# Moving row maxima and row scores behind the expert gating, and four groups of copies from VectorE to ScalarE

**Profile.** How to read it: one execution, slowest core, us unless ns; L and a number is a source line. 1 busy time by engine, 2 the same in 40 slices (tenths; PEclk the granted TensorE clock), 3 DMA queues, 4 the chain that set the end, 5 groups by cost and what they waited for, 6 DMA issues and landing times.

```text
span 474.8 us, 14063 instructions
## 1 busy us (share of the span) xinstructions
PE 396.5 (84%) x5356; PEld 291.3 (61%) x5356; DVE 334.5 (70%) x1122; ACT 174.5 (37%) x378; POOL 111.6 (24%) x182
## 2 busy tenths in 40 slices
PE   3277797798899889988998899889988998895577
PEld 2146461576587658765876577757775776485466
DVE  4935137677887788778877876789677967767463
ACT  1111340272338223823472337234633352433023
POOL 4600021012151215121522141224122401140204
PEclk9656799799999999999999989999999999978569
DMA  3750039106100510052005200440033000000000
GB/s 140 184 144 3 0 39 202 28 5 65 37 14 3 68 35 4 9 58 41 1 12 53 47 0 12 39 61 0 12 38 40 0 14 3 2 1 11 2 0 12
DMA packets 25251, 17.09 MB, mean 36 GB/s; under 512 B 2944, under 2 KB 23936, under 8 KB 25216
## 3 DMA queue, kind: packets, MB, share of 16 engines
q1 hardware_dynamic: 22176, 12.96, 16.3%
q10 hardware_dynamic: 3040, 3.67, 3.9%
HBM read 9.02 MB, written 1.05 MB: 21 GB/s over the span
## 4 chain that ended last, share of the span: by engine, by line
issue 33%; PE 27%; DVE 23%; POOL 9%; ACT 2%; SPq 2%; DMA 1%; DVEq 1%; POOLq 0%; ACTq 0%
POOL l_rs_s L392 4%; PE A L730 4%; PE A L727 4%; PE O L749 3%; DVE l_xn_s L1116 2%; DVE inter L1362 2%; DVE ga L1356 2%; SPq L300 2%; PE M L834 2%; DVE mx L1141 2%; POOL inter L421 1%; PE F L908 1%; POOL l_ve_s L389 1%; PE M L997 1%; PE F L876 1%
## 5 line engine op out<-in xcount | busy, mean ns | idle before, releaser
L421 POOL TENSOR_TENSOR inter<-inter,cbs 128x256 f32<-128x256 f32 x64 | 44.9, 729 | 102.3 <-ACT cbs L569 89.7
L389 POOL TENSOR_TENSOR l_ve_s<-l_mv_s,eps 128x2 f32<-128x2 f32 x32 | 6.3, 197 | 179.9 <-DVE l_mv_s L1111 179.9
L495 ACT ACTIVATE PT<-A 128x512 f32<-128x512 f32 x64 | 37.3, 595 | 18.8 <-PE A L730 17.3
L908 PE MATMUL F<-md_s,inter 128*128 128x128 f32 x288 | 42.6, 283 | 0.5 <-POOL inter L421 0.5
L1141 DVE TENSOR_REDUCE mx<-A 128x4 f32<-128x384 f32 x64 | 35.3, 552 | 9.8 <-PE A L707 9.4
L908 PEld LDWEIGHTS F<-md_s,inter 128*128 128x128 f32 x288 | 38.2, 194 | 4.5 <-POOL inter L421 2.2
L1116 DVE TENSOR_SCALAR l_xn_s<-x_s,l_mv_s,l_rs_s 128x128 f32<-128x128 f32 x64 | 25.0, 432 | 17.9 <-POOL l_rs_s L392 17.9
L834 PE MATMUL M<-PG,AT 128*128 128x128 f32 x256 | 36.8, 285 | 0.0
L561 ACT ACTIVATE gth<-M 128x256 f32<-128x256 f32 x48 | 18.4, 383 | 43.8 <-PE M L877 43.8
L702 PE MATMUL A<-mask_s,identb 128*128 128x384 bf16 x64 | 23.0, 360 | 12.7 <-DVE mx L1141 8.6
L876 PE MATMUL M<-x4T,mg_s 128*128 128x256 f32 x96 | 33.2, 429 | 0.2 <-DVE inter L1362 0.2
(11 more groups left out here) (241 smaller groups left out, 864.5 us busy)
## 6 DMA issues: line engine op xcount, KB each, us to landing
Q<-parts_s SPq DMA_DIRECT2D x40, 64.0 KB
K<-parts_s SPq DMA_DIRECT2D x40, 64.0 KB
x_s<-in_x SPq DMA_DIRECT2D x8, 128.0 KB, 2.2
ctxT_s<-in_ctxT SPq DMA_DIRECT2D x8, 128.0 KB, 2.2
ctx_all<-in_ctxT SPq DMA_DIRECT2D x1, 1024.0 KB, 9.3
ctxn<-in_ctx SPq DMA_DIRECT2D x8, 128.0 KB, 2.2
out<-y SPq DMA_DIRECT2D x8, 128.0 KB, 1.9
mg_s<-in_mg SPq DMA_DIRECT2D x1, 576.0 KB, 6.7
```

The source lines that it names most:

```text
L421: pool.tensor_tensor(inter[:, c, :], inter[:, c, :], cbs[:, c % 4, :], ALU.mult)\
L495: nc.scalar.activation(PT[:, n % 2, 8 * (k % 2):8 * (k % 2) + 8, :].rearrange("p h q -> p (h q)"), A[k % 2][:, :], ACT.Exp).then_inc(sem[" ...
L908: last = pe.matmul(Y[:, P * t:P * t + P], inter[:, c, P * t:P * t + P], md[:, c, :], start=(c == 0 and t == 0), stop=(c == MC - 1), skip_g ...
```

**Old kernel.**

| what | value |
|---|---|
| median of 3 runs (lowest, highest) | 480.87 us (477.0, 481.67) |
| the profiled execution's own time | 476.49 us |
| its span | 474.8 us |
| mean granted clock of TensorE | 0.921 of full speed |
| busy: TensorE matmul, VectorE, ScalarE, GpSimd | 396.5, 334.5, 174.5, 111.6 us |
| share of the chain that ended last: issue, TensorE, VectorE, GpSimd, ScalarE | 33%, 27%, 23%, 9%, 2% |

**Computes.**

```python
x = x + sliding_window_attention(layernorm(x), ctx)   # 16 heads of 8, window 64, softmax     (norm l1)
x = x + ffn(layernorm(x))      # act_quant -> ternary w1 -> depthwise conv -> silu
                               #   -> act_quant -> ternary w2                                 (norm l2)
x = x + linear_attention(layernorm(x), ctx)           # (q k^T / 8) v, no softmax             (norm l3)
x = x + moe(layernorm(x))      # 16 experts of 64 and a shared one of 128                     (norm l4)

def act_quant(x):
    scale = 127.0 / clip(max(abs(x), axis=-1), 1e-5)
    return clip(round(x * scale), -128, 127) / scale

def moe(x):
    scores = sigmoid(x @ gate_kernel) + gate_bias
    # of 4 groups of 4 experts keep the 2 with the largest sum of their top 2; of those the top 4 experts
    weights = 2.5 * top4 / sum(top4)
    inter = silu(x @ w_gate[e]) * (x @ w_up[e])       # all experts are computed densely
    return sum_e(combine[:, e] * (inter @ w_down[e])) + shared(x)
```

**Patch.**

- TensorE, expert stage: the eight units of row scores are spread anew among the `gate_up`, `combine` and `down` products. Two units instead of four stand ahead of `turn_weights`, and the transpose of the maxima (`max_rows`) stands behind `down` 7 instead of ahead of it.
- VectorE: `row_max` 0 and 1 leave the gating chain and follow it; the small operations of the first quantisation (`ffn_quant`) move into the chain. The maxima stand between `gate` and `gate_by_up` of chunks 3 to 8, the last two behind them.
- ScalarE takes over the copies of the values (`values_in`), the copy of M (`mix_out`) and the scaling of the first quantisation (`ffn_scale1`); VectorE keeps its rounding, in one operation.
- TensorE, ahead of the expert stage: `values_proj` stands before `turn3`, and `gram_values` 0 before `attend`.
- GpSimd: the second residual waits until the l3 normalisation has been applied.

```diff
@@ GpSimd
             def residual2(b):
                 have(pool, "x2", b)
+                have(pool, "l3_xn", b)
                 have(pool, "x3", b - 1)
@@ ScalarE
+            def ffn_scale1(b):
+                have(act, "q1_s", b)
+                have(act, "q1_int", b - 1)
+                for t in range(T):
+                    nc.scalar.activation(big1[:, t, :], xn["l2"][:, t, :], ACT.Copy, scale=s1[:, t:t + 1])\
+                        .then_inc(sem["q1_big"], 1)
+
+            def values_in(b):
+                have(act, "v_ps", b)
+                have(act, "pv_ps", b - 1)
+                src = A[0][:, :].rearrange("p (w h d) -> p w h d", h=HG, d=D0)
+                dst = V[:, :, :, :, :].rearrange("p n g h c -> p (n g) (h c)")
+                for h in range(HG):
+                    nc.scalar.activation(dst[:, :, (HG * D0 + D0) * h:(HG * D0 + D0) * h + D0], src[:, :, h, :], ACT.Copy)\
+                        .then_inc(sem["v_sb"], 1)
+
+            def mix_out(b):
+                have(act, "m_ps", b)
+                have(act, "a_ps", b - 1)
+                nc.scalar.activation(M[:, :], MB[0][:, 0:P], ACT.Copy).then_inc(sem["m_sb"], 1)
...
-            def moe(b):
+            def moe(b, quant):
...
                 for c in range(AHEAD, MC):
                     experts(b, c)
+                    if c == AHEAD and quant is not None:
+                        ffn_scale1(quant)
...
                 if stage2:
+                    mix_out(t - 1)
                     attend(t - 1)
+                if nxt:
+                    values_in(t + 1)
@@ TensorE, def experts(b, rows)
+                gate_up(b, 2)
                 scores(0)
-                gate_up(b, 2)
+                gate_up(b, 3)
                 scores(1)
-                gate_up(b, 3)
-                scores(2)
                 gate_up(b, 4)
-                scores(3)
                 turn_weights(b)
                 gate_up(b, 5)
                 combine(b, 0)
                 combine(b, 1)
-                scores(4)
+                scores(2)
                 gate_up(b, 6)
+                scores(3)
                 down(b, 0)
                 combine(b, 2)
-                scores(5)
+                gate_up(b, 7)
+                scores(4)
                 down(b, 1)
-                gate_up(b, 7)
                 down(b, 2)
                 combine(b, 3)
+                gate_up(b, 8)
+                scores(5)
                 down(b, 3)
                 scores(6)
-                gate_up(b, 8)
                 down(b, 4)
                 scores(7)
                 down(b, 5)
                 down(b, 6)
+                down(b, 7)
                 if rows is not None:
                     max_rows(rows)
-                down(b, 7)
                 down(b, 8)
@@ TensorE, def iteration
                     mix(t - 1, 12, H1)
-                    turn3(t - 1)
                 if nxt:
                     values_proj(t + 1)
                 if stage2:
+                    turn3(t - 1)
+                if stage1:
+                    gram_values(t, 0)
+                if stage2:
                     attend(t - 1)
                 if stage1:
-                    gram_values(t, 0)
                     gram_values(t, 1)
@@ VectorE, def ffn_quant(b), its end
                 v.tensor_scalar(s1[:, :], rc1[:, :], 127.0, None, ALU.mult).then_inc(sem["q1_s"], 1)
-                have(dve, "q1_s", b)
-                for t in range(T):
-                    v.tensor_scalar(big1[:, t, :], xn["l2"][:, t, :], s1[:, t:t + 1], MAGIC, ALU.mult, ALU.add)\
-                        .then_inc(sem["q1_big"], 1)
+
+            def ffn_round1(b):
                 have(dve, "q1_big", b)
                 have(dve, "q1T_ps", b - 1)
-                v.tensor_scalar(int1[:, :, :], big1[:, :, :], MAGIC, 127.0, ALU.subtract, ALU.min)\
+                v.tensor_scalar(int1[:, :, :], big1[:, :, :], MAGIC, MAGIC, ALU.add, ALU.subtract)\
                     .then_inc(sem["q1_int"], 1)
@@ VectorE, def route
-                           16: lambda: rows is None or row_max(rows, 0), 18: lambda: gate(b, 2),
-                           19: lambda: rows is None or row_max(rows, 1), 20: lambda: gate_by_up(b, 2)}
+                           16: lambda: quant is None or ffn_quant(quant), 18: lambda: gate(b, 2),
+                           20: lambda: gate_by_up(b, 2)}
@@ VectorE, def iteration
                     norm_apply("l3", x2, t - 1)
-                    mix_out(t - 1)
                     attend(t - 1)
-                if nxt:
-                    values_in(t + 1)
...
-                    route(t - 1, t + 1 if nxt else None, t if stage1 else None)
-                    gate(t - 1, 3)
-                    gate(t - 1, 4)
-                    for c in (3, 4):
-                        gate_by_up(t - 1, c)
-                        if nxt:
-                            row_max(t + 1, c - 1)
-                    for c in range(AHEAD, MC):
+                    route(t - 1, t if stage1 else None)
+                    for c in range(RING, MC):
                         gate(t - 1, c)
                         if nxt:
-                            row_max(t + 1, c - 1)
+                            row_max(t + 1, c - RING)
                         gate_by_up(t - 1, c)
-                        if stage1 and c == AHEAD:
-                            ffn_quant(t)
+                        if stage1 and c == AHEAD + 1:
+                            ffn_round1(t)
+                    if nxt:
+                        for k in range(MC - RING, 8):
+                            row_max(t + 1, k)
```

More of the change, by code:

```diff
@@ L59 @@
          "xres": 1, "xnT_ps": 1, "xnT_sb": 1, "qk_ps": 1, "qk_sb": 4, "split_r": 1, "split_mid": 1, "parts": 1,
-         "v_ps": 1, "v_sb": 1, "s_ps": 8, "rowmax": 8, "maxT_ps": 1, "max_hi": 1, "max_lo": 1,
+         "v_ps": 1, "v_sb": HG, "s_ps": 8, "rowmax": 8, "maxT_ps": 1, "max_hi": 1, "max_lo": 1,
          "st_ps": 8, "probs": 8, "pv_ps": NB, "rden": 2, "o_div": 2, "op_ps": 1, "x1": 1, "x1_kept": 1,
@@ L644, in iteration @@
                 if stage2:
-                    moe(t - 1)
+                    moe(t - 1, t if stage1 else None)
+                else:
+                    ffn_scale1(t)
             front(0)
             proj(0)
+            wait_made(act, s_fill, FILLS, "V")
+            values_in(0)
             load(act, "ffn", FFN_LOADS)
@@ L1125, in front_apply @@
                 norm_apply("l1", x_s, b)
[L1127 to L1134, removed]
             def row_max(b, k):
@@ L1263, in mix_in @@
                 v.tensor_copy(uslot[:, :], urow[:, b, :]).then_inc(sem["u_slot"], 1)
[L1265 to L1268, removed]
             def norm3(b):
@@ L1278, in attend, with route @@
                 norm_stats("l4", x3, b, "x3")
-            def route(b, rows, quant):
+            def route(b, quant):
                 n = [0]
@@ L1556, in _ @@
             setup_queries()
-            values_in(0)
             setup_bo()
```

**After the run.** Slower: a run takes 2.7% more time than it did.

| what | before | after |
|---|---|---|
| median, us (lowest, highest; runs) | 481.27 (477.0, 482.2; 4) | 492.96 (491.16, 496.83; 4) |
| span of the profiled execution, us | 474.8 | 491.1 |
| mean granted TensorE clock | 0.921 | 0.903 |
| busy VectorE, ScalarE, us | 334.5, 174.5 | 313.8, 185.8 |

(The kernel before has one run more here than ahead of the prediction.) The change makes the kernel slower: ratio 1.0272, 95% interval [1.0185, 1.0358]. The profiled execution of the kernel before, 476.49 us, is 4.8 us faster than the median and faster than every other run of that kernel (477.0 us and above); the changed kernel's profiled one, 492.95 us, is at its median. So the two profiled spans lie 16.3 us apart, the medians 11.7 us.

The account below looks back on a forecast made before the run. In the expert stage VectorE's gating chain bounds first, then dense TensorE. 1.1 + 0.4 - 0.35, about +1.1 us in each of six iterations, less 0.7 us in the last two, gives nearly +6 us: 486 us, range 477 to 492.

Parts of the forecast that it names:

- half clock "in each iteration": Behind TensorE's waits in the expert stage: granted 0.50 for 2.90 us, some 1.45 us lost per iteration; winning it back gives about 475 us.
- The units behind the turn: Expert stage, TensorE: two units of row scores at 0.54 us move from idle time into the dense part, costing 1.1 us.
- The maxima's transpose one product later: Expert stage, TensorE: the transpose moves behind one more down product and delays the next norm, adding 0.4 us.
- The gain ahead of the turn: VectorE's gating chain: 0.15 us saved in it, and 0.2 us from copies leaving VectorE ahead of it; 0.35 us together.
- The last two iterations: The last two iterations, set apart from the six that score rows: a gain of 0.7 us.
- The copies to ScalarE: Ahead of the gating: value copies and M copy leave VectorE, saving 0.2 us per iteration.

**Why the prediction was wrong.**

The prediction said 486 us, slower by about 1%, with a range to 492 us; the kernel took 492.96 us, 2.7% more than before [1.0185, 1.0358]. (Its sum, nearly +6 us on 480.87, comes to almost 487 us.) The direction was right, by the cost of the moved units; a second cost, of the clock, was not in the sum.

**The main cause.** The new order leaves TensorE one wait of 2.85 us ahead of the weight turn (where the gating's weights are transposed), where before it was about 1.5 us and 0.25 us with two units of row scores and two products between, and sends two more units of row scores behind the turn, where TensorE has no idle time. The units cost 1.16 us in each of six iterations. The wait costs clock: behind it TensorE is granted half clock (1.2 instead of 2.4 GHz) for some 3 us in five of six iterations of the profiled execution, 1.56 us each, against one of six in that of the kernel before. With five unread products in the wait, and nothing else changed, the granted clock behind it was 1.00 in all six iterations and the kernel took 481.93 us, 11.0 us less than the changed kernel and level with before (1.0006 [0.997, 1.0042]). With the new order alone put into the kernel before, it took 487.94 us (1.0119 [1.0041, 1.0196]); with the old order put back into the changed kernel, 476.89 us (0.9851 [0.9791, 0.991]). The Trainium skill describes in "TensorE: Matmul & The Clock Gate", section "HAM oscillation — how this bites in real kernels", a matmul kernel whose waits for DMA between short bursts throttle the array again. By that a wait costs more than its own length, and the traces agree (half clock behind five of six waits of 2.85 us, behind none of six of 0.5 to 0.7 us), with waits shorter than that section's.

**The step that failed: half clock "in each iteration".** The prediction read one iteration, found a granted 0.50 for 2.90 us behind its waits, and took that as the state of every iteration. So the clock appeared only as something that could be won back, and the sum has no term for half clock that a longer wait brings. In the execution that it read, five of six iterations ran that stretch at 1.00, four of them in 11.32 to 11.34 us and one in 11.40 us; the one that was read took 12.65 us. The windows of the other five, in the same trace, would have shown it. In the changed kernel's profile the longer wait made the exception the rule: 6.4 us of the 16.3 us between the two profiles. How much of the 11.7 us between the medians it is stays open, since the profiled execution of the kernel before was its fastest and none of the slower ones was traced. What the half clock costs the changed kernel is measured apart from that, by the 11.0 us that the filled wait gave back (8.5 us against 490.45 us, the time of a kernel that differs from the changed one in its setup alone and was timed in the same rounds).

**The units behind the turn: right.** The estimate was 1.1 us for two units; the stretch grew by 1.16 us at full clock, and TensorE stayed dense in it.

**The maxima's transpose one product later: right sign, too large.** The estimate was 0.4 us of waiting for the next norm, because this transpose now stands behind one more down product. TensorE's wait for the norm rose from 0.24 to 0.38 us, by 0.14 us.

**The gain ahead of the turn: smaller than estimated.** The estimate was 0.35 us, 0.15 us in the gating chain and 0.2 us from an earlier start. In the iteration that was read the chain got 0.32 us shorter (7.85 to 7.53 us), but started 0.14 us later behind the transpose that opens the FFN (29.17 against 29.03 us), by as much as the wait for the norm had grown. The turn came 0.1 to 0.4 us earlier in all but the first of the six iterations.

**The setup: left out.** The value copies of sample 0, ahead of the first iteration, move to ScalarE too, and the first FFN transpose came 3.2 us later in the profiled execution (91.72 against 88.54 us). The sum had nothing for it. Moving these copies behind the row transfers brought it to 91.12 us, which is within what executions of the same setup differ by (91.72, 91.94 and 93.99 us); the cause is not settled.

**The last two iterations: a gain of 0.7 us was expected, a loss of 0.5 us came.** The seventh iteration's stretch behind the turn ran at a granted 0.73 (11.6 us; 9.3 us with the wait filled), as it had before the change (0.74, 11.5 us).

**The copies to ScalarE: not settled.** The prediction gave those of the values and of M 0.2 us per iteration. With the old order kept they, the split first quantisation, the reordering ahead of the expert stage and GpSimd's later residual made the kernel about 1.5% faster together (476.89 us), setup included. Which of them did it was not tested, and the profiles don't show the gain (a span of 478.3 us, against 474.8 us in the fastest execution of before). The Trainium skill says in "Perfetto Trace Analysis", section "Optimizing Scalar/DVE Operations", that handing work to ScalarE may make sense where VectorE is saturated; VectorE was busy for 334.5 of 474.8 us here, and no run shows what the copies alone are worth.

**What to carry to other kernels.**

Look at the granted clock of the same stretch in every iteration before taking one as typical; a state that comes in one iteration of six can become the rule. Hold the profiled execution's time against the median too: the one of the kernel before was 4.8 us faster, so its counts need not be those of a typical run. One long wait of TensorE can cost more than its own length, so work that fills a wait may be worth more than its own length as well: these two units of scores cost 1.16 us behind the turn and, by leaving the wait empty, up to 1.56 us more. (Whether it is the length of the wait or its being in one piece was not separated: the idle time in sum grew too, from some 1.8 to 2.85 us in the iteration that was read.) Where a wait can't be filled with useful products, unread ones that fit inside it are worth a try: here they gave back 11 us.

**What the runs showed of the hardware that was not expected.**

- Five extra products per iteration, 2.32 us of TensorE's time in each, made the changed kernel 11.0 us faster.
- Half clock behind the waits of the six iterations: five of six behind 2.85 us, four of six behind about 2.48 us, one of six where a wait of up to 1.7 us and one of about 0.3 us had work between, none of six behind 0.5 to 0.7 us. In the same kernel the same wait had it in one iteration and not in the next (14.02 and 12.50 us behind waits of 2.85 and 2.86 us). Nor does the length of the last wait decide in the seventh iteration: behind 2.66 us in the kernel before the granted clock was 0.74, behind 2.65 us with the old order put back it was 1.00.
- The setup's eight additions to the query weights on VectorE took 3.34 us with the value copies on VectorE and 5.30 us with these copies on ScalarE ahead of the weight loads; with the copies behind the row transfers they took 3.33 us. In the slow case they run (17.74 to 23.04 us) beside one of GpSimd's operations on two tensors and all of its selections (17.72 to 22.58 us), in the two others only beside the last 2.3 us of the selections. That they hinder each other was not tested.
